# Layer 0 of a four-layer decoder: fold weights in fewer passes, prepare the next stage's inputs in the tail of the one before

**Profiler page.** The page is one execution under the profiler, slowest core; times in us unless marked ns, Lnnn a source line. Parts: engine busy times, 40 slices in busy tenths (PEclk is TensorE's granted clock), DMA queues, the critical chain, the costliest instruction groups (busy, mean ns, idle before and its releaser), DMA issues. The chain is left out here.

```text
span 2531.2 us, 43944 instructions
## 1 busy us (share of the span) xinstructions
PE 2238.1 (88%) x16042; PEld 1509.5 (60%) x16042; DVE 1566.1 (62%) x3642; ACT 1212.5 (48%) x2038; POOL 666.8 (26%) x868
## 2 busy tenths in 40 slices
PE   3789999998889999949999998799998799599996
PEld 2678744444445799924444444467665445589995
DVE  6635377884463212169999955666567455767775
ACT  7553245666342111136777774522443334257774
POOL 6010232321201033241111002100356310345581
PEclk8789998998998999969999999789999899699998
DMA  7000132220203299832131101031111210589995
GB/s 252 18 1 1 41 56 40 47 44 18 43 24 123 87 334 333 292 108 45 27 51 27 27 7 47 2 111 45 31 28 19 58 20 2 207 291 375 381 374 218
DMA packets 86521, 269.01 MB, mean 106 GB/s; under 512 B 25354, under 2 KB 43906, under 8 KB 70300
## 3 DMA queue, kind: packets, MB, share of 16 engines
q1 hardware_dynamic: 70628, 233.10, 29.8%
q0 software_dynamic: 15680, 33.12, 4.0%
HBM read 207.36 MB, written 23.94 MB: 91 GB/s over the span
## 5 line engine op out<-in xcount | busy, mean ns | idle before, releaser
L1684 ACT ACTIVATE prob<-st_ps 128x1024 f32<-128x1024 f32 x448 | 412.5, 933 | 154.2 <-PE st_ps L1539 152.3
L1704 DVE TENSOR_REDUCE cmax<-ring 128x1 f32<-128x512 f32 x640 | 401.0, 682 | 39.5 <-PE ring L1547 38.5
L3180 PE MATMUL A<-xbT,w 128*128 128x128 f32 x2512 | 301.7, 276 | 1.6 <-issue 1.0
L3180 PEld LDWEIGHTS A<-xbT,w 128*128 128x128 f32 x2512 | 291.5, 193 | 2.3 <-issue 1.4
L1586 PE MATMUL acc<-prob,v 128*32 128x256 f32 (+2 forms) x3200 | 259.6, 397 | 5.0 <-DVE byq L1736 4.0
L1539 PE MATMUL st_ps<-qst,kst 64*128 64x512 f32 (+3 forms) x560 | 135.5, 482 | 5.1 <-DMA qst<-parts 2.9
L1700 DVE CUSTOM_DVE_ANT_0 masked<-ring,causal_wide 128x512 bf16<-128x512 f32 (+3 forms) x256 | 113.4, 485 | 39.9 <-PE ring L1547 38.7
L1547 PE MATMUL ring<-kst,qst 48*128 48x512 f32 (+3 forms) x560 | 132.6, 398 | 3.7 <-DVE cmax L1700 1.8
L1586 PEld LDWEIGHTS acc<-prob,v 128*32 128x32 f32 x3200 | 64.3, 108 | 105.9 <-issue 89.6
L3473 DVE TENSOR_TENSOR plain<-parts,A 128x512 f32<-128x512 f32 x39 | 26.8, 686 | 156.4 <-ACT parts L3293 156.4
L1539 PEld LDWEIGHTS st_ps<-qst,kst 64*128 64x128 f32 x560 | 53.8, 189 | 110.5 <-issue 71.0
(11 more groups left out here) (511 smaller groups left out, 4993.4 us busy)
## 6 DMA issues: line engine op xcount, KB each, us to landing
w<-L3f_W_dram SPq DMA_DIRECT2D x79, 1026.0 KB, 8.8
w<-L1f_W_dram SPq DMA_DIRECT2D x39, 1536.0 KB, 8.7
room<-y_rows_dram SPq DMA_DIRECT2D x8, 1024.0 KB, 9.5
kst<-parts SPq DMA_DIRECT2D x120, 64.0 KB, 2.4
qst<-parts SPq DMA_DIRECT2D x120, 64.0 KB, 2.4
gate<-L2f_gates_dram SPq DMA_DIRECT2D x5, 1536.0 KB, 6.9
first<-parts SPq DMA_DIRECT2D x96, 64.0 KB, 2.4
qT<-dense SPq DMA_DIRECT2D x84, 64.0 KB, 2.4
```

The lines of the kernel that those rows point to most:

```text
L1684: act.activation(prob[:, step % PROBS, 2 * p:2 * p + 2, 0:n], st_ps[:, p, :, 0:n], ACT.Exp, scale=scale)\
L1704: dve.tensor_reduce(cmax[:, a, t:t + 1, k0 // CH], spot(key)[:, 0:k1 - k0], AX.X, ALU.max)\
L3180: mm = pe.matmul(A[:, j % 2 * 2 + a, f * TB:(f + 1) * TB], up_w(w[:, j % WB], a, k, f), xbT[:, j % 2, k, :], start=(k == 0), stop=(k == KT ...
```

**Old kernel.**

| what | value |
|---|---|
| median of 3 runs | 2539.54 us (2534.34 to 2544.18) |
| the profiled execution's own time; its span | 2533.26 us; 2531.2 us |
| stretch 0 to 88.08 us: recurrence and folding | TensorE busy 33.5 us, VectorE 62.9, ScalarE 64.8, GpSimd 45.1 |
| stretch 88.08 to 107.90 us: first norm | TensorE 16.4, VectorE 14.4, ScalarE 15.7 |
| stretch 107.90 to 147.00 us: cross attention, start of its norm | TensorE 32.8 (granted clock 0.67), VectorE 10.6, ScalarE 10.7, GpSimd 10.9 |
| stretch 147.00 to 176.00 us: second norm | TensorE 27.4 (granted clock 0.98), VectorE 8.8, ScalarE 15.2 |
| adding the projection's bias to xT on GpSimd | 2 instructions, 10.9 us, begun at 130.58 us |
| a plain pass of 128 x 2048 on ScalarE (con_hi from PSUM) | 1.88 us |

**Computes.**

```python
x = layernorm(x + min_gru(x, w_i, w_f, w_h))            # x: 2 x 1024 x 256, a scan over 1024 tokens
x = layernorm(x + cross(x, ctx, mask, qkv_w, proj_w, proj_b))   # 77 context tokens
x = layernorm(x + butterfly_ffn(x, ...))

# min_gru
diff = softplus(-x * w_f) - softplus(-x * w_i)
h[t] = sigmoid(-diff[t]) * h[t-1] + sigmoid(diff[t]) * max(0.5 + x*w_h, sigmoid(x*w_h))  # as the kernel forms it
# cross
attn = softmax(q k^T * 32**-0.5), zero where mask == 0
out = swapaxes(attn @ v, 1, 2).reshape(B, N, C) @ proj_w.T + proj_b
# butterfly_ffn: two chains of 10 butterfly stages around a gelu; they are linear, so they can be folded into the weights
h = gelu(butterfly(x @ W_exp + b_exp, up_weights) + up_bias)
y = butterfly(h, down_weights) @ W_con + b_con + down_bias
```

**Change tried.**

- Loads of the padding masks and their conversion on VectorE (`load_pads`, `pads`) move behind other loads and behind the third scan. Coefficients 8 and 9 of the up chain are loaded together, ahead of the store of the half-folded weights.
- The residues are made with a minus-identity in fp32r, 512 columns at a time, in place of fp32 matmuls of 256 and 128 columns. The writes of `up_hi` and `up_lo` take the rows in the order of the destination.
- `0.5 + x*w_h` of the third and fourth block is made by ScalarE; two groups of ScalarE instructions swap places.
- `wide_keys`: the key products of the cross attention are made in the tail of the first norm, from weights loaded at its start.
- x plus the projection's bias is written by ScalarE into `env.x`, ordered by the tiles of the second norm, in place of GpSimd's addition in xT; the second norm takes its residual from there.
- `first_parts`: the first 512 tokens' high and low parts are made on VectorE inside the second norm.
- The clean-up at the end of the first two stages is split into two.

```diff
-def row_norm(nc, env, products, rows=None, kept=True, ahead=None, masks=None, route=None, front=None):
-    extra = 1 if route or front else 0
+def row_norm(nc, env, products, rows=None, kept=True, ahead=None, masks=None, route=None, front=None, tail=None, residual=None, between=None):
+    extra = 1 if route or front or tail else 0
...
                 mm = products(pe, t, y_ps[:, t % RING, 0:D], kept)
                 if not kept:
                     for k in range(KT):
-                        mm = pe.matmul(y_ps[:, t % RING, k * P:(k + 1) * P], env.xT[:, k, tokens(t)], env.ident[:, :],
-                                       start=False, stop=True, skip_group_check=True)
+                        mm = pe.matmul(y_ps[:, t % RING, k * P:(k + 1) * P], residual(k, t) if residual else env.xT[:, k, tokens(t)],
+                                       env.ident[:, :], start=False, stop=True, skip_group_check=True)
...
             for t in range(NT - LAG, NT):
                 turn(t)
                 first_projection(t + LAG)
+                if tail:
+                    tail.multiply(pe, tail_ps, t - (NT - LAG))
...
                 if front and front.lower and t in (11, 13, 15):
                     front.lower(dve, front_ps[:, :], (11, 13, 15).index(t))
+                if between:
+                    between(dve, t, s.stored)
             measure(NT - 1)
+            if tail:
+                tail.keep(dve, tail_ps, 0)
             invert(NT // 2 - 1)
             offset(NT // 2 - 1)
+            if tail:
+                tail.keep(dve, tail_ps, 1)
             if front and front.lower:
...
+    minus = sbuf(nc, st, "minus_r", [P, P], F32R)
...
     high_w = fold.up_hi[:, :, :].rearrange("p k (n r) -> p k r n", r=NB8)
-    low_w = fold.up_lo[:, :, :].rearrange("p k (n r) -> p k r n", r=NB8)
+    up_by_row = up_w.rearrange("p k r n -> p k n r")
+    high_rows, low_rows = (to[:, :, :].rearrange("p k (n r) -> p k n r", r=NB8) for to in (fold.up_hi, fold.up_lo))
...
-        up_coefs(8, 1)
-        begin.load_pads(sp)
         sp.wait_ge(s.down_stored, 16)
         sp.dma_start(down_rows[:, :, :], dram["fold_down"].rearrange("(f n) d -> n f d", n=P)).then_inc(s.down_back, 16)
+        up_coefs(8, 2)
         sp.wait_ge(s.up_kept, 2)
         sp.dma_start(dram["fold_up"].rearrange("(f n) d -> n f d", n=P), up_rows[:, :, :]).then_inc(s.up_stored, 16)
-        up_coefs(9, 1)
         sp.wait_ge(s.up_stored, 16)
         sp.dma_start(up_rows[:, :, :], dram["fold_up"].rearrange("(p r) d -> p r d", p=P)).then_inc(s.up_back, 16)
         sp.dma_start(env.x[:, :, :], dram["x"].rearrange("(t p) d -> p t d", p=P)).then_inc(s.x_loaded, 16)
         sp.dma_start(env.ctxT[:, :, :], dram["ctxT"].rearrange("(k p) t -> p k t", p=P)).then_inc(s.x_loaded, 16)
+        begin.load_pads(sp)
...
-        pe.wait_ge(begin.minus_shaped, 1)
+        pe.wait_ge(s.minus_kept, 1)
         pe.wait_ge(s.con_high, 1)
-        for f in range(NB8):
-            mm = pe.matmul(A[:, f, :], begin.minus[:, :], fold.con_hi[:, f, :].bitcast(F32), start=False, stop=True, skip_group_check=True)
+        for f in range(0, NB8, 2):
+            mm = pe.matmul(A[:, f:f + 2, :], minus[:, :], fold.con_hi[:, f:f + 2, :], start=False, stop=True, skip_group_check=True)
         mm.then_inc(s.con_left, 1)
         pe.wait_ge(s.con_low, 1)
         for r in range(NB8):
         mm.then_inc(s.second_bias, 1)
         pe.wait_ge(s.w_high, 1)
         for k in range(KT):
-            for r in range(NB8):
-                mm = pe.matmul(up_w[:, k, r, :], begin.minus[:, :], high_w[:, k, r, :].bitcast(F32), start=False, stop=True, skip_group_check=True)
+            for r in range(0, NB8, 4):
+                mm = pe.matmul(up_w[:, k, r:r + 4, :], minus[:, :], high_w[:, k, r:r + 4, :], start=False, stop=True, skip_group_check=True)
         mm.then_inc(s.w_left, 1)
+    def keep_minus(act):
+        act.wait_ge(begin.minus_shaped, 1)
+        act.activation(minus[:, :], begin.minus[:, :], ACT.Copy).then_inc(s.minus_kept, 1)
...
     def keep_up_high(act):
         act.wait_ge(s.second_up, 1)
-        act.activation(high_w, up_w, ACT.Copy).then_inc(s.w_high, 1)
+        act.activation(high_rows, up_by_row, ACT.Copy).then_inc(s.w_high, 1)
     def keep_up_low(act):
         act.wait_ge(s.w_left, 1)
-        act.activation(low_w, up_w, ACT.Copy).then_inc(s.w_low, 1)
+        act.activation(low_rows, up_by_row, ACT.Copy).then_inc(s.w_low, 1)
...
                     if n >= 2:
+                        act.wait_ge(s.scanned, n - 1)
+                        act.activation(hid[:, z, :], env.xT[:, k, b * S:(b + 1) * S], ACT.Identity, bias=begin.half[:, 0:1],
+                                       scale=w["h"][:, k:k + 1]).then_inc(s.lifted, 1)
                         act.wait_ge(s.top_done, n - 1)
                     act.activation(low[:, z, :], env.xT[:, k, b * S:(b + 1) * S], ACT.Sigmoid, scale=w["h"][:, k:k + 1]).then_inc(s.sig_done, 1)
                     act.wait_ge(s.diff_done, n + 1)
-                    if n >= 2:
-                        act.wait_ge(s.scanned, n - 1)
                     act.activation(gate[:, z, 1, :], diff[:, n, :], ACT.Sigmoid).then_inc(s.gates_done, 1)
                     act.activation(gate[:, z, 0, :], diff[:, n, :], ACT.Sigmoid, scale=-1.0).then_inc(s.gates_done, 1)
+                beside.keep_minus(act)
...
                 beside.first_down(act)
                 sides(2)
+                sides(3)
                 beside.first_up(act)
-                sides(3)
                 exponents(2)
...
-                    dve.wait_ge(s.half_done, n + 1)
+                    if n < 2:
+                        dve.wait_ge(s.half_done, n + 1)
+                    else:
+                        dve.wait_ge(s.lifted, n - 1)
...
                 soften(1)
-                begin.pads(dve)
                 beside.chain(dve, 3)
                 soften(2)
                 soften(3)
                 for n in range(len(items)):
-                    if n >= 2:
-                        dve.wait_ge(s.scanned, n - 1)
-                        hidden(n)
                     scan(n)
-        row_norm(nc, env, turned(env, lambda k, t: h_out[:, k, t * P:(t + 1) * P]), ahead=ahead)
-def wide_cross(nc, env, dram, loaded):
+                    if n == 2:
+                        begin.pads(dve)
+        row_norm(nc, env, turned(env, lambda k, t: h_out[:, k, t * P:(t + 1) * P]), ahead=ahead, tail=tail)
...
+def wide_keys(nc, env, dram, proj_b, mask_i):
+    NK = NB * M
+    wkT, wq = env.w3[:, 0], env.w3[:, 1]
+    keyT = env.wide[:, 3 * KT * D:3 * KT * D + KT * NK].rearrange("p (k n) -> p k n", k=KT)
+    qkT = env.wide[:, 0:KT * NK].rearrange("p (k n) -> p k n", k=KT)
+    s = sems(nc, "loaded key_ready key_kept qk_ready qk_kept")
+    def load(sp):
+        for i, n in enumerate(("wkT", "wq", "wvT")):
+            sp.dma_start(env.w3[:, i], dram["L0x_" + n].rearrange("(k p) n -> p k n", p=P)).then_inc(s.loaded, 16)
+        sp.dma_start(proj_b[:, :], dram["L0x_proj_b"]).then_inc(s.loaded, 16)
+        sp.dma_start(mask_i[:, :], dram["L0x_mask"].rearrange("(m a) -> m a", a=1)).then_inc(s.loaded, 16)
+        sp.wait_ge(s.loaded, 80)
+    def bank(ps, m):
+        return ps[:, m * NK:(m + 1) * NK]
+    def multiply(pe, ps, i):
+        if i == 0:
+            pe.wait_ge(s.loaded, 80)
+            for m in range(KT):
+                for k in range(KT):
+                    mm = pe.matmul(bank(ps, m), wkT[:, k, m * P:(m + 1) * P], env.ctxT[:, k, :], start=(m == 0 and k == 0),
+                                   stop=(k == KT - 1), skip_group_check=True)
+            mm.then_inc(s.key_ready, 1)
+        if i in (2, 3):
+            m = i - 2
+            if m == 0:
+                pe.wait_ge(s.key_kept, 1)
+            for k in range(KT):
+                mm = pe.matmul(bank(ps, m), wq[:, k, m * P:(m + 1) * P], keyT[:, k, :], start=(m == 0 and k == 0),
+                               stop=(k == KT - 1), skip_group_check=True)
+            if m:
+                mm.then_inc(s.qk_ready, 1)
+    def keep(dve, ps, i):
+        both = ps[:, 0:KT * NK].rearrange("p (m n) -> p m n", m=KT)
+        if i == 0:
+            dve.wait_ge(s.key_ready, 1)
+            dve.tensor_copy(keyT[:, :, :], both).then_inc(s.key_kept, 1)
+        else:
+            dve.wait_ge(s.qk_ready, 1)
+            dve.tensor_copy(qkT[:, :, :], both).then_inc(s.qk_kept, 1)
+    return named(load=load, multiply=multiply, keep=keep, qkT=qkT)
+def wide_cross(nc, env, dram, proj_b, mask_i, qkT, x_parts):
...
             def _(sp):
-                sp.dma_start(proj_b[:, :], dram.proj_b).then_inc(s.proj_loaded, 16)
-                sp.dma_start(mask_i[:, :], dram.mask.rearrange("(m a) -> m a", a=1)).then_inc(s.proj_loaded, 16)
                 sp.dma_start(projT[:, :, :], dram.projT.rearrange("(k p) n -> p k n", p=P)).then_inc(s.proj_loaded, 16)
-            @block.gpsimd
-            def _(pool):
```

(93 more changed lines are left out.)

**Forecast.** Short chains between engines, not one busy engine, were taken to bound layer 0, the first 185 us. Terms summed to 28.5 us, less 2 us given back: 26.5 us off 2539.5 us, 2513 us; range 2503 to 2525 us, 8 times in 10.

**Effect.** The kernel now needs 1.3% less time.

The changed kernel took 2503.75 us (2502.37 to 2507.48, 3 runs) against 2539.54 us: 35.8 us less, a ratio of 0.9865 with a 95% interval from 0.9844 to 0.9887. The profiled execution took 2502.37 us, the fastest of the three, its span 2500.6 us.

What follows compares the result with a forecast made beforehand.

Steps and rivals of the forecast that it cites:

- Fold: First stage of layer 0: earlier VectorE down chain, shorter residues and contiguous writes take about 10 us off.
- Key products in the first norm's tail: Before cross attention's scores: key products fill TensorE's waits in the norm's tail, at about 1 us of delay; 4.5 us off.
- GpSimd's addition of the bias: End of cross attention: ScalarE's 3.99 us wait for GpSimd goes, its two shuffles fit in idle time; about 3.5 us off.
- The forecast's way to a slower kernel: Four strided ScalarE passes cost some 10 us each instead of 2 us, adding 32 us: about 2545 us; slower given 0.02.
- Second norm: TensorE paces layer 0's second norm; contiguous residual weights save 0.38 us a tile over 16 tiles, 6 us.
- Butterfly: Butterfly's start in layer 0: TensorE's 4.55 us wait for the first parts, now made in the norm; 4.5 us off.
- The 2 us given back: Layer 0: 2 us allowed against the gain for one more clean-up between stages and the parts' work on VectorE.
- The gain should stay: Behind layer 0: nothing there is changed, so layer 0's gain should last to the end.

**Why the prediction was nearly right.**

The forecast was 26.5 us off, 2513 us; 35.8 us came, to 2503.75 us, close to the low end of its range (2503 to 2525 us). The direction and each cause held; several sizes did not, and one term was missing. The cause of the gain is that layer 0 lost five waits and slow passes, one after the other on the path: in the traces the butterfly's first product comes 34.4 us earlier (183.06 to 148.62 us), against 35.8 us in the timed medians and 30.9 us between the two traced executions.

- **Fold, forecast 10 us: 11.75 us.** The mechanism was right for the residues and writes. The residue of up_hi (the high part of the folded up weights) fell from 7.83 to 2.07 us, and the writes of up_hi and of the kept residue up_lo from 3.90 and 3.83 to 1.86 and 1.87 us. With fp32 residues and strided writes put back alone the next stage started 8.4 us later; they are the largest single part. Of the masks the forecast said that VectorE's second down chain would start up to 10 us earlier. That was right at the start and mostly lost on the way: the chain began 10.7 us earlier (33.19 instead of 43.90 us) and ended 4.5 us earlier (49.78 instead of 54.24 us). The forecast put this down to transfers and ScalarE; it was GpSimd, whose own chain now ran beside it and made VectorE's operation of 0.42 us take 0.83 us. With the masks put back, loads and conversion, the next stage started 4.8 us later. The Trainium skill, on the page "SBUF — State Buffer", section "SBUF: two separate sides", says that VectorE and GpSimd lock a shared pair of ports for a whole instruction, in VectorE's case also when it reads two inputs from SBUF while GpSimd reads SBUF. The trace agrees: 0.83 us against 0.42 us for such an operation.
- The scans, which now end the stage, ended 7.2 us earlier (83.26 to 76.06 us): 4.5 us from the chain, 1.5 us from two passes of 0.73 us that ScalarE took over (`0.5 + x*w_h`), 1.6 us from a VectorE pass that no longer ran beside GpSimd (2.29 instead of 3.87 us), less 0.4 us for the masks' conversion, which now stands between the scans. This split is read from the two traces; no run put these passes back alone.
- The two parts of the fold overlap: 8.4 and 4.8 us make 13.2 us, more than the 11.75 us that both gave. The later line ends the stage, and each line also moves the other: with the residues and writes put back the scans ended 3.7 us later, with the masks put back up_lo ended 4.7 us later.
- **Key products in the first norm's tail, forecast 4.5 us: 5.0 us,** with the change of stages in it, where TensorE now waits 1.71 us instead of 0.73 us; with the products put back alone the first score came 5.6 us later. The two rounds with their copies had taken 6.0 us (107.95 to 113.91 us), not the 5.5 us that the forecast read. The tail cost nothing that shows, not the 1 us allowed: the norm took 19.5 us from its first product to its last store in both traces.
- **GpSimd's addition of the bias, forecast 3.5 us: 3.7 us.** ScalarE's two passes that replace it (x plus the bias, shuffled into the order of the next tiles) took 3.98 us each, twice a plain pass of that size (1.88 us), but fell into ScalarE's idle time: TensorE waited 0.29 us for the exponent behind the first. The reads stand 16 bytes apart. The Trainium skill, on the same page, section "Door 1: The DMA port swizzle", says that SBUF works in lines of 16 bytes and that each access in a new line pays extra; the shuffle's 3.98 us against 1.88 us agrees. The forecast's way to a slower kernel, 10 us for each of four strided passes, had no row behind it; they took 3.98 us twice and, reading PSUM, 1.86 and 1.87 us.
- **Second norm, forecast 6 us: 6.6 us.** With GpSimd's addition and the strided residual put back, the wait of 3.9 us, the 0.99 us a tile and a norm of 37.4 us instead of 30.7 us were all back. The forecast's 0.38 us a tile showed at full clock only (tiles 1.91 us apart before, 1.53 us after). In the first tiles, at a granted clock of 0.50, four residual products took 1.10 us before and 1.06 us after; there part of the gain is that the clock rose sooner.
- **Butterfly, forecast 4.5 us: 3.0 us.** This term was mis-sized: of TensorE's 4.55 us wait for the first 512 tokens' high and low parts, 1.53 us stayed, since they belong to the change of stages. This is read from the two traces; no run put the parts back alone.
- **The 2 us given back** for one more clean-up between stages and for the parts' work did not show as a term of its own: the clean-up is in the waits above, and the parts' 1.9 us on VectorE did not lengthen the norm (with the strided residual put back and the parts kept in it, it took 37.4 us, as in the kernel before without them).
- **Missing: 4.4 us between the first score and the last output.** The first 32 scores took 3.77 us instead of 7.11 us, and the eight value products behind them 1.89 us instead of 3.47 us, because TensorE's granted clock stayed at 1.00 (2.4 GHz), where it had been 0.50 (1.2 GHz) from 108 to 124 us. My theory after the result was that key products in the norm's tail hold the clock. It holds only in part. Without work in the tail the clock fell in the tail, and the scores took 7.1 us, whether the keys stood in the cross attention or amid the norm. With the products in the tail, other kernels of nearly the same schedule lost the clock too, later, and took 5.3 to 6.6 us, and 7.1 us where the products were made again ahead of the scores. Of the five traces with the products in the tail, only that of the changed kernel kept it throughout; the changed kernel's two other executions took 2503.75 and 2507.48 us, at a mean granted clock of 0.932 and 0.929 instead of 0.935. So part of these 4.4 us is not a sure gain of the change; what decides it stays open.
- **"The gain should stay"** held for the times but not for the pair of traces: of 34.4 us, 30.6 us were left at the end. Of the 3.8 us, 3.7 us went in two stretches of unchanged code. One, from 345 us in the changed kernel, took 27.90 us instead of 26.63 us; the other, from 550 us, took 19.03 us instead of 16.64 us, and the same 127 matmuls kept TensorE busy for 17.87 us instead of 15.18 us. The granted clock was lower in both (0.57 instead of 0.62, and 0.64 instead of 0.79). Why it was lower is open. That the clock gave 4.4 us in layer 0 and went with 3.7 us lost later, so that the two nearly cancel in the traces, is luck and no merit of the forecast.

**What to carry to other kernels.**

Where two lines of work meet at the end of a stage, price a change by the line that ends second: the first gain is capped there, and both parts are needed for the whole (of 11.75 us, 3.3 us came without the shorter residues and writes, 6.9 us with the masks where they had been). When a start moves earlier, ask what then runs beside it: here a 10.7 us earlier start on VectorE arrived as 4.5 us, because it met GpSimd. A wait before a stage holds the change of stages too; here 1.53 of 4.55 us stayed. A gain that hangs on TensorE's clock is counted apart, since here it came in one of five traces with the products in the tail.

**What the runs showed of the hardware.**

- TensorE's granted clock fell from 1.00 to 0.50 in one of two kernels whose TensorE rows over the 14 us before agreed within 0.04 us: with 4.8 of 5.5 us busy, then 1.7 us idle, it was 1.00 through the next 3.8 us in one and 0.71 on average in the other.
- ScalarE read PSUM in another order at no cost (1.86 us for 128 x 2048 with a step of 512 bytes between elements, 1.88 us plain), where writing SBUF with a step of 32 bytes took 3.90 us and reading SBUF with a step of 16 bytes 3.98 us.
- Four TensorE products with weights loaded at a step of 16 bytes took 0.99 us, 0.61 us contiguous, at full clock; at half clock the first tiles show 1.10 and 1.06 us.
- An operation of VectorE on two SBUF inputs took 0.42 us alone and 0.83 us beside GpSimd's chain; a chain of them took 16.6 us (33.19 to 49.78 us) instead of 10.3 us (43.90 to 54.24 us).
